# Final stage of an attention and mixture-of-experts layer: two loads moved ahead, the last sum divided

## The diff under test

The first two chunks of the even array are loaded once the last even scatter has landed, without a wait for the last odd one. Of the last chunk's sum GpSimd takes tokens 0 and 1 of each partition, VectorE tokens 2 and 3, just ahead of its statistics of that chunk.

```diff
+EVEN_FIRST = 2
...
-            for side in range(2):
-                sp.wait_ge(scattered[side], 16 * (E // 2))
-            for c in range(CHUNKS):
-                for side, dst in enumerate((fin, fin_odd)):
-                    sp.dma_start(dst[:, c], sum_rows(acc_of[side], c)).then_inc(acc_loaded[c], 16)
+            def load_sum(side, c):
+                sp.dma_start((fin, fin_odd)[side][:, c], sum_rows(acc_of[side], c)).then_inc(acc_loaded[c], 16)
+
+            sp.wait_ge(scattered[0], 16 * (E // 2))
+            for c in range(EVEN_FIRST):
+                load_sum(0, c)
+            sp.wait_ge(scattered[1], 16 * (E // 2))
+            for c in range(EVEN_FIRST):
+                load_sum(1, c)
+            for c in range(EVEN_FIRST, CHUNKS):
+                for side in range(2):
+                    load_sum(side, c)
...
             for c in range(CHUNKS):
                 pool.wait_ge(acc_loaded[c], 32)
-                nc.gpsimd.tensor_tensor(fin[:, c], fin[:, c], fin_odd[:, c], ALU.add).then_inc(s["fin_added"], 1)
+                part = slice(0, FT if c < CHUNKS - 1 else FT // 2)
+                nc.gpsimd.tensor_tensor(fin[:, c, part], fin[:, c, part], fin_odd[:, c, part], ALU.add
+                                        ).then_inc(s["fin_added"], 1)
...
             def fin_stats(c):
+                if c == CHUNKS - 1:
+                    dve.wait_ge(acc_loaded[c], 32)
+                    half = slice(FT // 2, FT)
+                    V.tensor_tensor(fin[:, c, half], fin[:, c, half], fin_odd[:, c, half], ALU.add
+                                    ).then_inc(s["fin_added_v"], 1)
+                    dve.wait_ge(s["fin_added_v"], 1)
                 dve.wait_ge(s["fin_added"], c + 1)
```

More of the change, by code:

```diff
@@ L218, in moe_layer @@
             xg_turned xg_copied h_ready gelu_done yT_ready yT_copied y2_ready y2_scaled scattered0 scattered1 nothing_set odd_cleared fin_added
-            fin_bn fin_aggr fin_var fin_rstd fin_shift fin_std fin_done fin_done_v fin_stored""".split()
+            fin_bn fin_aggr fin_var fin_rstd fin_shift fin_std fin_done fin_done_v fin_stored fin_added_v""".split()
         s = {n: sem(n) for n in names}
```

## The program it belongs to

```python
x = _layernorm(x + _L0_attn_ref(x, ...))
# in _L0_ffn_ref: each expert picks cap = 1.5 * 4096 / 48 = 128 tokens
y = y.reshape(E, cap, D) * w[..., None]
out = jnp.zeros_like(xf).at[idx.reshape(-1)].add(y.reshape(-1, D))
# and around it
x = _layernorm(x + _L0_ffn_ref(x, ...))
```

## The kernel as it stood

| | |
|---|---|
| time, median of 3 | 1539.04 us |
| the profiled execution: time, span | 1536.52 us, 1534.6 us |
| 16 loads of the last stage, 512 KB each, issued | 1499.28 to 1506.94 us |
| GpSimd's adds, 8, of 2.33 to 2.35 us, start of the first and of the last | 1504.33, 1523.09 us |
| VectorE's statistics of the last chunk start | 1525.65 us |
| DMA engines, 1504.3 to 1523 us | full, 401 to 413 GB/s |
| DMA engines, 1499 to 1504.3 us | 0.75 busy, 257 GB/s |

### One profiled run, no edit

The page is one execution under the profiler, slowest core; times in us unless marked ns, Lnnn a source line. Parts: engine busy times, 40 slices in busy tenths (PEclk is TensorE's granted clock), DMA queues, the critical chain, the costliest instruction groups (busy, mean ns, idle before and its releaser), DMA issues.

```text
span 1534.6 us, 31306 instructions
## 1 busy us (share of the span) xinstructions
PE 1359.3 (89%) x12256; PEld 663.9 (43%) x12256; DVE 1107.8 (72%) x3416; ACT 740.5 (48%) x1196; POOL 244.3 (16%) x296
## 2 busy tenths in 40 slices
PE   8899999999999999999999999999960199999990
PEld 5453333333333323333332333333550199999980
DVE  5588778777777777787777878772479878863335
ACT  3333555565555556555456456556530044434444
POOL 4233000000000000000000000001120134444435
PEclk9999999999999999999999999999985599999995
DMA  7886433023243112212212200003369268989868
GB/s 216 256 265 224 102 93 93 9 81 79 75 133 72 47 59 68 67 60 68 67 60 49 86 4 7 9 5 95 106 220 362 90 194 234 250 242 246 237 156 332
DMA packets 157042, 196.34 MB, mean 128 GB/s; under 512 B 29408, under 2 KB 117376, under 8 KB 155808
## 3 DMA queue, kind: packets, MB, share of 16 engines
q1 hardware_dynamic: 147680, 181.76, 38.5%
q0 software_dynamic: 9216, 12.59, 4.0%
HBM read 149.75 MB, written 48.75 MB: 129 GB/s over the span
## 4 chain that ended last, share of the span: by engine, by line
PE 75%; DVE 13%; ACT 5%; DMA 2%; issue 2%; SPq 1%; POOL 1%; ACTq 0%; DVEq 0%; POOLq 0%
PE banks L1545 16%; PE banks L1534 14%; PE banks L1492 14%; PE banks L1788 12%; PE banks L1506 5%; ACT probs L795 4%; DVE dump L993 3%; PE banks L1803 3%; PE banks L1466 2%; DVE mpart L997 2%; PE banks L1572 2%; DVE top_i L1169 1%; DVE top_v L1167 1%; DMA q_split<-parts 1%; DVE logits L1171 1%
## 5 line engine op out<-in xcount | busy, mean ns | idle before, releaser
L795 ACT ACTIVATE probs<-banks 128x1024 f32<-128x1024 f32 (+3 forms) x640 | 538.3, 893 | 427.1 <-PE banks L1506 328.9
L993 DVE CUSTOM_DVE_ANT_0 dump<-banks,bq 128x512 f32<-128x512 f32 (+3 forms) x896 | 520.6, 631 | 142.5 <-PE banks L1534 140.5
L1534 PE MATMUL banks<-K,Q 96*128 96x512 bf16 (+3 forms) x1280 | 435.6, 350 | 16.6 <-DVE mpart L993 6.6
L1492 PE MATMUL banks<-Q,K 99*128 99x512 bf16 (+3 forms) x1280 | 401.0, 349 | 12.7 <-ACT probs L795 9.8
L1545 PE MATMUL banks<-probs,Vs 128*32 128x512 f32 (+3 forms) x2560 | 300.0, 541 | 0.2 <-ACT probs L795 0.2
L1534 PEld LDWEIGHTS banks<-K,Q 96*128 96x128 bf16 x1280 | 123.7, 97 | 318.3 <-DVE mpart L993 150.9
L997 DVE TENSOR_REDUCE mpart<-banks 128x1 f32<-128x512 f32 (+3 forms) x384 | 189.2, 550 | 53.4 <-PE banks L1534 52.9
L1788 PE MATMUL banks<-xgT,w 128*128 128x128 f32 x1536 | 195.2, 286 | 1.2 <-DVE xgT L1330 1.2
L1492 PEld LDWEIGHTS banks<-Q,K 99*128 99x128 bf16 x1280 | 122.8, 98 | 166.0 <-ACT probs L795 92.9
L1788 PEld LDWEIGHTS banks<-xgT,w 128*128 128x128 f32 x1536 | 186.1, 197 | 9.4 <-issue 9.4
L865 ACT ACTIVATE hid<-banks,b_c 128x128 f32<-128x128 f32 x384 | 109.8, 369 | 150.8 <-PE banks L1788 150.8
(11 more groups left out here) (171 smaller groups left out, 1080.5 us busy)
## 6 DMA issues: line engine op xcount, KB each, us to landing
w<-L_ffn_W SPq DMA_DIRECT2D x48, 1024.0 KB, 5.9
bq<-bias_wide SPq DMA_DIRECT2D x8, 2048.0 KB, 8.4
w<-L_ffn_W SPq DMA_DIRECT2D x48, 256.0 KB, 9.6
v_groups<-v_st SPq DMA_DIRECT2D x8, 1024.0 KB, 8.2
Vs<-v_groups SPq DMA_DIRECT2D x8, 1024.0 KB, 5.8
q_split<-parts SPq DMA_DIRECT2D x48, 128.0 KB
k_split<-parts SPq DMA_DIRECT2D x48, 128.0 KB
Q<-q_split SPq DMA_DIRECT2D x32, 192.0 KB, 3.0
```

Source lines behind the costliest of these rows:

```text
L795: nc.scalar.activation(probs[:, kt % 2, half, :, q0:QB], ps[:, 2 * half:2 * half + 2, q0:QB], ACT.Exp).then_inc(s["exp_done"], 1)
L993: V.tensor_tensor_reduce(out=dump[:, place, 0:width], in0=bank[:, 0:width], in1=bq_of[p][:, h, col:col + width][:, ::-1], scale=1.0, scala ...
L1492: last = mm(ps[:, h, q0:QB], lhsT=Ks[p][0:ROWS + MROWS, h, kt * P:(kt + 1) * P], rhs=Qs[p][0:ROWS + MROWS, h, qb * QB + q0:(qb + 1) * QB], ...
L1534: mm(ring_bank(g, (t, h))[:, 0:(hi - lo) * P], lhsT=Qs[p][0:ROWS, h, i * P:(i + 1) * P], rhs=Ks[p][0:ROWS, h, lo * P:hi * P], start=True, ...
```

## A guess before measuring

The chain of waits after the last odd scatter was taken to bound the kernel, through eight GpSimd adds, VectorE, ScalarE and the last store. 1.1 + 1.2 - 0.8 = 1.5 us off 1539.04 gave 1537.5 us, range 1536.3 to 1539.6.

## Timing with the edit

The edit hardly moved the run time (+0.29%).

The changed kernel took 1545.22 us (median of 19 runs, 1542.34 to 1550.32), the kernel before 1540.73 us in the same comparison (19 runs, 1538.53 to 1547.05): ratio 1.0029, interval 1.002 to 1.0039, so about 4.5 us slower.

The account below looks back on a forecast made before the run.

Parts of the forecast that it names:

- The slower way that was named: Last odd scatter: early loads delay it and odd loads by up to 2.5 us, ending near 1540.5; slower by over 0.3%: 0.03.
- Two even loads go out about 2 us earlier into nearly idle engines: After the last even scatter, issued 2.31 us before the odd one: two even loads go out about 2 us earlier.
- The first odd load leaves 0.39 us earlier, its even partner already landed, and lands 1.1 us sooner: First odd load, ahead of GpSimd's first add: leaves 0.39 us earlier, should land about 1.1 us sooner, an estimate.
- Six adds behind the first are bound by GpSimd, so the row moves up: GpSimd's adds of 2.35 us in the last stage: six behind the first move up by 1.1 us.
- VectorE's variance step was held until the add's end: VectorE before GpSimd's last add ends: variance step took 1.38 us against 0.17 unhindered; that wait of 1.2 us goes.
- The shared last sum gains 1.2 and costs 0.8: Last chunk's sum: saves a 1.2 us wait, costs about 0.7 us for VectorE's half and 0.1 for its semaphore.

## Afterwards

### Why the prediction was wrong

The prediction said 1537.5 us, 1.5 us less than before, with 94% on a change within 0.3%. The kernel became 0.29% slower (1.002 to 1.0039), about 4.5 us. That this is still within 0.3% is luck: the direction was wrong, and the mechanism missing. The slower way that was named, early loads in front of the last scatter's packets and an end near 1540.5 us, did happen in part, but it was priced as a mere delay. The main cause: GpSimd's first add comes 2.07 us later in the traces, its successors then run back to back, and an add that has begun holds up VectorE's small shift operation until it ends, so that VectorE gets through one chunk in two adds. Over the stage that operation was busy 6.3 us instead of 1.3, and the stage from first add to end took 33.19 us instead of 30.27. Delaying the first add alone by 2.6 us, in the otherwise unchanged kernel, gave the same pattern and 1.0052 of before, though its last add ended no later. Pacing the adds of the changed kernel behind the shifts removed the holds and brought it from 1.0029 to 1.0013.

- **"Two even loads go out about 2 us earlier into nearly idle engines": right in part.** They were issued 1.42 us after the last scatter, against 3.84 us before. But the DMA engines were not idle: before the change, from 1497.00 to 1499.22 us, they were 0.50 busy with 59 GB/s. The loads ran beside that scatter, which landed after 5.29 us instead of 3.78 (4.13 to 4.29 in three other kernels with early loads, 3.77 to 3.82 in three without). The Trainium skill, page "DMA: Bandwidth & Descriptors", section "Queues, rings and completion order", says that a DMA engine takes turns between the queues it has work for, packet by packet; the trace agrees as far as it goes, with the scatter on one queue, the loads on another, and the scatter 0.35 us or more later.
- **"The first odd load leaves 0.39 us earlier, its even partner already landed, and lands 1.1 us sooner": this is the step that failed first.** It left 0.43 us earlier only if counted from the scatter's landing; with that landing 1.51 us late it was issued 5.31 us after the last scatter's issue instead of 4.23. Its even partner had not landed: that took 5.1 us from its issue and ended 1.2 us after the odd load's issue. The odd load landed 0.51 us later than before, not 1.1 us sooner, and the add waited another 1.80 us behind that landing, instead of 0.24. From the early loads' issue to that landing the DMA engines moved some 2.2 MB (222 GB/s over 3.89 us, then 338 GB/s over 3.85 us), the last scatter's share among it; before the change it was 1.28 MB from the first load's issue on (267 GB/s over 4.81 us), for the same pair of 1.05 MB. Putting two even chunks ahead also costs by mere order: issued after the scatter, in that order, they made the first add 1.47 us later and the kernel 1.0028.
- **"Six adds behind the first are bound by GpSimd, so the row moves up": wrong.** In the kernel before, they were 2.55 to 2.69 us apart where one takes 2.35, five of them with 0.20 to 0.22 us of waiting for the load and the first with 0.36. The row was paced by the loads. That 0.2 us was no waste: in it the shift operation started less than 0.1 us ahead of the next add. The sum had no term for the loss of that gap; it is the hold, 5.0 us more busy time of the shift.
- **"VectorE's variance step was held until the add's end": right, and not carried on.** The prediction read the 1.38 us step, freed it, and did not ask what would be held instead. The step's busy time did fall, from 6.0 to 3.2 us, and the shift's rose by 5.0. The hold passed from one operation to another of the same engine. The Trainium skill, page "SBUF — State Buffer", section "SBUF: two separate sides", says that VectorE and GpSimd share one pair of ports, that a VectorE operation in a two-port mode needs it, or one with two SBUF inputs beside a GpSimd operation that reads SBUF, and that whoever comes first keeps it for the whole instruction. The traces agree: the shift, which reads two SBUF tensors, took 2.18 us instead of 0.16 when an add had begun, and ended with it, while statistics of 1.41 us and the reciprocal of 0.17 us ran beside adds unchanged.
- **"The shared last sum gains 1.2 and costs 0.8": about right.** With it alone the stage was 0.6 us shorter in the trace (first add to end 29.80 against 30.27 us) and the time was 1.0004 of before (0.9993 to 1.0015). VectorE's half took 0.69 us, and 0.72 us until the statistics behind it started, where 0.8 was forecast, but nothing of this can be seen in the timed runs.

What stays open: in all four kernels with early loads (both changes together, the loads alone, the adds paced, one load early) the first add started 1.80 to 3.22 us after the recorded landing of its odd load, with nothing named that it waited for; in the four without, after 0.08 to 0.24 us. In these traces all 32 completions that the add waits for, 16 for each load of its chunk, are recorded by that landing, so no part of the chunk is seen to come late. This wait is 1.56 us of the 2.07 by which the first add was late, and no run isolates its cause. That the late first add sets off the holds doesn't depend on it, as the kernel with only that add delayed shows. Open too is why the kernel with one load early was 1.0034 of before by time, when its trace has one hold and a stage only 1.2 us longer.

### What to carry to other kernels

Where GpSimd and VectorE work through chunks in step, write down which VectorE operations stretch to the end of a GpSimd operation, and before moving anything ask which of them will meet the next GpSimd operation when its gap closes. A short idle time of GpSimd may be what lets such an operation through; a wait that fixes that order costs some 0.45 us a chunk here and protects from holds of 2 us. Before pulling half of a pair forward, ask what is still in flight and whose turn it takes: two even chunks ahead of the odd ones made the first pair complete 1.6 us later by their order alone. And look at the start of the consumer, not at the landing of the load: with one chunk early the pair landed 1.07 us sooner, and the add still started 0.68 us later.

### What the runs showed of the hardware

- A VectorE operation on 128x4 elements with two tensor inputs lasts 0.16 us alone and up to 2.20 us when a GpSimd add of 2.35 us has just begun; the single-input variance step is held in the same way (up to 1.38 us against 0.17), the reciprocal and bn_stats are not (0.17 and 1.41 us beside adds).
- Starting GpSimd's adds 2.6 us late made the whole stage 5.51 us longer, although the last add ended no later than before (29.94 against 30.00 us after the last scatter's issue).
- A load that is issued while a scattering DMA is under way delayed that scatter's landing from 3.8 to between 4.13 and 5.29 us.
- The gains of a stage are hidden by what lies ahead of it: the last scatter was issued anywhere between 1495.44 and 1507.23 us in eight traces of the same work; TensorE's mean granted clock was 0.958 in the trace with the earliest and 0.946 in the one with the latest.
